# Weight preparation moved between engines and stages, and the state-space stage's u and chunk carries made in two halves of batches

**Profiler page.** The page is one execution under the profiler, slowest core; times in us unless marked ns, Lnnn a source line. Parts: engine busy times, 40 slices in busy tenths (PEclk is TensorE's granted clock), DMA queues, the critical chain, the costliest instruction groups (busy, mean ns, idle before and its releaser), DMA issues. The chain is left out here.

```text
span 1301.4 us, 27430 instructions
## 1 busy us (share of the span) xinstructions
PE 1169.7 (90%) x7406; PEld 525.2 (40%) x7406; DVE 947.1 (73%) x2956; ACT 928.2 (71%) x1417; POOL 652.3 (50%) x1096
## 2 busy tenths in 40 slices
PE   4889999999999999948899839899979999999994
PEld 1222222322232322213566539577733444444432
DVE  5777777777777777637588877556566888888774
ACT  3979999999999999948556674355445666666664
POOL 5526656665655555334455540224233566666534
PEclk7989999999999999979899969899989999999998
DMA  5664555555555555600970003000000000000001
GB/s 157 143 123 97 106 114 103 110 107 112 108 107 105 108 106 110 118 15 1 228 237 19 1 2 130 1 0 0 1 0 1 10 9 16 16 8 17 9 17 33
DMA packets 71701, 87.97 MB, mean 68 GB/s; under 512 B 10369, under 2 KB 65191, under 8 KB 66023
## 3 DMA queue, kind: packets, MB, share of 16 engines
q1 hardware_dynamic: 69326, 85.81, 30.4%
q10 hardware_dynamic: 2296, 1.25, 0.4%
HBM read 63.84 MB, written 31.59 MB: 73 GB/s over the span
## 5 line engine op out<-in xcount | busy, mean ns | idle before, releaser
L600 ACT ACTIVATE a_probs<-a_S 128x1024 f32<-128x1024 f32 x512 | 492.3, 1035 | 61.0 <-DVE a_S L775 56.3
L775 DVE TENSOR_TENSOR a_S<-a_S,a_tables 128x256 f32<-128x256 f32 (+1 forms) x512 | 279.4, 561 | 129.3 <-PE a_S L629 124.4
L636 PE MATMUL a_O<-a_probs,a_V 128*32 128x512 f32 x2048 | 276.2, 612 | 1.7
L629 PE MATMUL a_S<-a_Qs,a_Ks 48*128 48x512 bf16 x1024 | 182.1, 388 | 34.8 <-ACT a_probs L600 29.3
L629 PEld LDWEIGHTS a_S<-a_Qs,a_Ks 48*128 48x128 bf16 x1024 | 43.6, 93 | 254.2 <-ACT a_probs L600 218.6
L2321 ACT ACTIVATE e_hid<-e_H 128x512 f32<-128x512 f32 x128 | 69.4, 594 | 48.1 <-PE e_H L2429 48.1
L2005 ACT ACTIVATE g_hid<-g_H,w_b 128x512 f32<-128x512 f32 x64 | 43.8, 687 | 57.2 <-PE g_H L2039 57.2
L481 POOL CAST w_first_parts<-a_whole 128x512 bf16<-128x512 f32 x15 | 9.1, 609 | 138.6 <-DVE a_whole L785 138.6
L2427 PE MATMUL e_H<-e_gated,w_We 64*128 64x512 f32 x256 | 73.2, 648 | 1.2 <-ACT e_hid L2321 1.2
L636 PEld LDWEIGHTS a_O<-a_probs,a_V 128*32 128x32 f32 x2048 | 40.4, 108 | 78.8 <-issue 64.8
L2438 PE MATMUL e_O<-e_hid,w_We 128*64 128x512 f32 x256 | 68.7, 609 | 0.4 <-ACT e_hid L2321 0.4
(11 more groups left out here) (431 smaller groups left out, 2466.9 us busy)
## 6 DMA issues: line engine op xcount, KB each, us to landing
a_parts_dram<-a_parts SPq DMA_DIRECT2D x62, 192.0 KB, 5.7
a_Qs<-a_parts_dram SPq DMA_DIRECT2D x60, 192.0 KB
m_taps_by_step<-h_taps SPq DMA_DIRECT2D x8, 1024.0 KB, 13.6
m_taps<-m_taps_by_step SPq DMA_DIRECT2D x8, 1024.0 KB, 5.1
a_Qs<-a_parts_dram SPq DMA_DIRECT2D x60, 128.0 KB
a_parts_dram<-w_first_parts SPq DMA_DIRECT2D x32, 192.0 KB, 2.7
a_Ks<-a_parts_dram SPq DMA_DIRECT2D x30, 192.0 KB
a_Qs<-a_parts_dram SPq DMA_DIRECT2D x68, 64.0 KB
```

The source lines that it names most:

```text
L600: act.activation(probs[n % KEPT][:], S[n % RING][:], ACT.Exp).then_inc(exped, 1)
L629: mm = pe.matmul(S[n % RING][:, par, :], Ks[p][rows, pr, kb * P:(kb + 1) * P], Qs[p][Q_OF(kb)][rows, pr, :], start=True, stop=True)
L636: mm = pe.matmul(O[VC * j:VC * (j + 1), :], V[q][:, kb, HG * g + j, :], probs[(2 * m + j // 2) % KEPT][:, j % 2, :], start=(kb == 0), stop ...
L775: v.tensor_tensor(s[:, :, where], s[:, :, where], wide, ALU.mult).then_inc(corrected, 1)
```

**Timings so far.**

| what | value |
|---|---|
| time, median of 3 | 1303.67 us (1303.56 to 1304.56) |
| the profiled execution: its own time, its span | 1303.26 us, 1301.4 us |
| busy share of the span: PE, DVE, ACT, POOL | 90%, 73%, 71%, 50% |
| TensorE clock granted over the span | 0.962 |
| the part of attention around batch B-2, 545 to 590 us: L600 on ACT, one instruction | 0.96 to 1.03 us |
| there, eight instructions of L636 on PE, at 575.54 us | 1.07 us |
| in mlp, DVE's L2062, four instructions, at 820.72 us | 0.88 us |
| swiglu's end: DVE's two reciprocals, at 755.85 and 756.32 us | 0.55 and 0.49 us |

**Computes.**

```python
x = x + layernorm(attention(layernorm(x), ...))    # 16 heads of 8
x = x + layernorm(swiglu(layernorm(x), ...))       # hidden 384
# the state-space layer with its MLP
u = rmsnorm(x_in, scale1)
s = s * dA + u_t[..., None] * dB                   # for each step t; 16 states per feature
y = einsum("bdn,dn->bd", s, C_ssm)
x1 = x_in + y + u * D_ssm
h = gelu(rmsnorm(x1, scale2) @ w1 + b1) @ w2 + b2
x = x + layernorm(x1 + h)                          # x_in = layernorm(x)
# the experts' layer
cont = sigmoid(x_in @ enc_W + enc_b) @ s2c_W + s2c_b
logits = tanh(cont @ rW1 + rb1) @ rW2 + rb2        # top 2 of 8 experts, then decode
x = x + layernorm(decoded)
```

**Patch.** In attention, `prepare_next_stage` moves from the start of POOL's body of batch B-2 to its end, behind the norms of batch B-4. In swiglu, the router's fold moves here from mlp (PE into a free bank, ACT in place of DVE for the copies), `select` is made by ACT, and the root of u's norm is taken and inverted apart from x's. In state_space, u is made in two halves of eight batches, 19 chunks of each half by DVE and 13 by ACT; PE computes the end states of one half after the other, with half the columns to an instruction, and DVE carries them per half; the reciprocal for x's norm comes behind u, POOL clears `blocks` without waiting for u, and POOL scales w1 at its end. In mlp, the fold and the scaling are gone, and DVE takes the statistics of batch 1 before the first norm.

```diff
@@ attention, POOL
             def body(t, p, first=False, ahead=True, more=True, fresh=True):
-                if isinstance(t, int) and t == B - 2:
-                    prepare_next_stage()
                 if not isinstance(t, int) or t >= 2:
                     out_norm.add_to(pool, t - 2, p)
                 if not ahead:
...
                     next_norm.invert(pool, t - 2, core.xrstd, p)
                     if not more:
                         next_norm.invert(pool, t - 1, core.xrstd, 1 - p)
+                    else:
+                        prepare_next_stage()
                     return
@@ Weights
-        step.mark(v.tensor_copy(self.select.rearrange("p k m -> p (k m)"), self.table[:, 0:PAIRS * P]))
+        v.wait_ge(self.shaped, self.SELECTED)
...
+    def take_selection(self, act):
+        act.wait_ge(*self.experts)
+        act.activation(self.select.rearrange("p k m -> p (k m)"), self.table[:, 0:self.select.shape[1] * P], ACT.Copy).then_inc(self.shaped, 1)
+
+    def take_turned(self, act, ps):
+        act.wait_ge(self.shaped, self.SELECTED)
+        act.wait_ge(self.folded, self.TURNED)
+        act.activation(self.s2cT, ps[0:self.s2cT.shape[0], 0:self.s2cT.shape[1]], ACT.Copy).then_inc(self.folded, 1)
+
+    def take_folded(self, act, ps):
         HC, M = self.s2rW.shape[1:]
+        act.wait_ge(self.folded, self.FOLDED)
+        act.activation(self.rb1[:], ps[0:64, HC * M:HC * M + 1], ACT.Identity, bias=self.rb1[:])
+        act.activation(self.s2rW.rearrange("p m k -> p (m k)"), ps[:, 0:HC * M], ACT.Copy).then_inc(self.folded, 1)
@@ swiglu, ACT, PE and DVE
+            OUT[1].read(act, B // 2)
+            W.take_selection(act)
+            W.take_turned(act, G[0])
+            W.take_folded(act, G[0])
             act.wait_ge(steps, ROOTS)
-            act.activation(roots[:], roots[:], ACT.Sqrt).then_inc(rooted, 1)
+            act.activation(uroots[:], uroots[:], ACT.Sqrt).then_inc(rooted, 1)
+            act.activation(xroots, xroots, ACT.Sqrt).then_inc(rooted, 1)
...
             down(1, B // 2)
+            W.fold_router(core, pe, G[0])
...
             v.wait_ge(rooted, 2)
-            tick.mark(v.reciprocal(core.xrstd[:, 0:B], roots[:, 0]))
-            tick.step(v.reciprocal(core.urstd[:, 0:B], roots[:, 1]))
+            tick.step(v.reciprocal(core.urstd[:, 0:B], uroots[:]))
@@ state_space, POOL
-            pool.wait_ge(dve_ready, U)
             for p in range(2):
                 pool.memset(blocks[p][:], 0.0).then_inc(zeroed, 1)
+            pool.wait_ge(dve_ready, UPPER)
...
+            pool.wait_ge(*W.mlp)
+            pool.tensor_tensor(W.w1[:], W.w1[:], W.scale2[:].to_broadcast(list(W.w1.shape)), ALU.mult)
@@ state_space, ACT
-            for b in range(B - ACT_U, B):
-                for c in range(NT):
+            for half in range(HALVES):
+                for b, c in chunks[half][DVE_CHUNKS:]:
                     op = act.activation(u[:, b, c], X[:, b, c], ACT.Identity, bias=ushift[:, b, c:c + 1],
                                         scale=core.urstd[:, b, c:c + 1])
-            op.then_inc(act_ready, 1)
+                op.then_inc(act_ready, 1)
+            act.wait_ge(dve_ready, UPPER)
@@ state_space, PE
-            pe.wait_ge(dve_ready, U)
-            pe.wait_ge(act_ready, ACT_UPPER)
-            for g in range(GROUPS):
...
+            for half in range(HALVES):
+                pe.wait_ge(dve_ready, SHIFT + half + 1)
+                pe.wait_ge(act_ready, half + 1)
+                for g in range(GROUPS):
+                    out = ends(half, g // ROWS)[:, g % ROWS]
+                    for j in range(4):
+                        d = 4 * g + j
+                        mm = pe.matmul(out[2 * N * j:2 * N * (j + 1)].rearrange("p (b c) -> p b c", b=HALF),
+                                       falls[:, d:d + 2].rearrange("p d n -> p (d n)"),
+                                       u[:, half * HALF:(half + 1) * HALF, 0:CARRY, d],
+                                       start=True, stop=True, skip_group_check=True)
+                    if g % ROWS == ROWS - 1:
+                        mm.then_inc(ends_full, 1)
@@ state_space, DVE
-            for b in range(B - ACT_U):
-                for c in range(NT):
...
+            shift_by(ushift, core.urstd)
+            for half in range(HALVES):
+                for b, c in chunks[half][:DVE_CHUNKS]:
                     op = v.tensor_scalar(u[:, b, c], X[:, b, c], core.xmean[:, b, c:c + 1], core.urstd[:, b, c:c + 1],
                                          ALU.subtract, ALU.mult)
+                op.then_inc(dve_ready, 1)
+            v.reciprocal(core.xrstd[:, 0:B], core.xrstd[:, 0:B]).then_inc(dve_ready, 1)
+            v.wait_ge(dve_ready, UPPER_ROOTS)
+            shift_by(shift, core.xrstd)
+            for half in range(HALVES):
+                of_half = slice(half * HALF * CARRY, (half + 1) * HALF * CARRY)
+                for k in range(TAKES):
+                    v.wait_ge(ends_full, half * TAKES + k + 1)
+                    g = slice(k * ROWS, (k + 1) * ROWS)
+                    tick.mark(v.tensor_tensor(state[:, g, of_half], ends(half, k),
+                                              flt.coef[:, g].unsqueeze(2).to_broadcast([P, ROWS, HALF * CARRY]), ALU.mult))
+                tick.settle()
...
+                for c in range(1, CARRY):
+                    tick.step(v.tensor_tensor(fading, by_chunk[:, :, :, c - 1],
+                                              flt.fade[:].unsqueeze(2).to_broadcast([P, GROUPS, HALF]), ALU.mult))
+                    tick.step(v.tensor_tensor(by_chunk[:, :, :, c], by_chunk[:, :, :, c], fading, ALU.add))
@@ mlp, PE and DVE
-            W.fold_router(core, pe, folding)
-            pe.wait_ge(scaled, 1)
...
             power.squares_of(v, 0, Y[:, 1])
-            v.wait_ge(*W.mlp)
-            v.tensor_scalar(w1[:], w1[:], s2[:], None, ALU.mult).then_inc(scaled, 1)
-            W.take_turned(v, folding)
+            power.moments_of(v, 1, Y[:, 2], only_stats=True)
             rms_norm_first()
-            W.take_folded(v, folding)
-            power.squares_of(v, 1, Y[:, 2])
+            power.squares_of(v, 1)
             take_T(0, 0)
```

More of the change, by code:

```diff
@@ L179, in moments_of, with squares_of @@
         v.scalar_tensor_tensor(self.var4[:, k], spread, 4.0 / D, square, ALU.mult, ALU.add).then_inc(self.steps, 1)
-    def squares_of(self, v, u, src):
+    def squares_of(self, v, u, src=None):
         at = lambda n: u * self.MEASURE + (self.start + n)
         st, diff, spread, square = self.st[:, u], self.diff[:, u], self.spread[:, u], self.square[:, u]
-        for c in range(self.core.NT):
-            op = v.bn_stats(st[:, c], src[:, c])
-        op.then_inc(self.steps, 1)
+        if src is not None:
+            for c in range(self.core.NT):
+                op = v.bn_stats(st[:, c], src[:, c])
+            op.then_inc(self.steps, 1)
         v.wait_ge(self.steps, at(1))
@@ L1073, in make_constants @@
         self.made = made.n
-    SHAPED = 25
+    SELECTED, SHAPED = 1, 25
     def shape_biases(self, nc, ctx, v, scratch):
@@ L1083, in shape_biases @@
         rest = picked = scratch[:, 0:HH + M + 2 * D]
-        step = Tally(v, self.shaped)
+        step = Tally(v, self.shaped, start=self.SELECTED)
         v.wait_ge(*self.experts)
-        step.mark(v.tensor_copy(self.select.rearrange("p k m -> p (k m)"), self.table[:, 0:PAIRS * P]))
+        v.wait_ge(self.shaped, self.SELECTED)
         step.step(v.tensor_copy(part[0], self.biases[:]))
@@ L1103, in shape_biases @@
         step.settle()
-        assert step.n == self.SHAPED
+        assert step.start + step.n == self.SHAPED
     TURNED, TAKEN, FOLDED, MERGED = range(1, 5)
@@ L1118, in fold_router @@
         pe.matmul(ps[0:64, HC * M:HC * M + 1], self.rW1[:], self.s2cb[0:M], start=True, stop=True).then_inc(self.folded, 1)
[L1120 to L1125, removed]
+    def take_selection(self, act):
[6 more added lines that the diff above has]
+    def take_folded(self, act, ps):
         HC, M = self.s2rW.shape[1:]
-        v.wait_ge(self.folded, self.FOLDED)
-        v.tensor_tensor(self.rb1[:], ps[0:64, HC * M:HC * M + 1], self.rb1[:], ALU.add)
-        v.tensor_copy(self.s2rW.rearrange("p m k -> p (m k)"), ps[:, 0:HC * M]).then_inc(self.folded, 1)
+        act.wait_ge(self.folded, self.FOLDED)
+        act.activation(self.rb1[:], ps[0:64, HC * M:HC * M + 1], ACT.Identity, bias=self.rb1[:])
+        act.activation(self.s2rW.rearrange("p m k -> p (m k)"), ps[:, 0:HC * M], ACT.Copy).then_inc(self.folded, 1)
     def load(self, nc, eng, n):
@@ L1452, in swiglu @@
         mean, var = (sb(n, [P, B, NT]) for n in ("mean", "var"))
-        roots = sb("roots", [P, 2, B, NT])
+        uroots, xroots = sb("uroots", [P, B, NT]), core.xrstd[:, 0:B]
         out = Norm(core, ctx, "f_out", core.yst[:, 1:B + 1], affine=False)
@@ L1707, in _ @@
             moments(v, tick, core.xst[:], core.xmean[:, 0:B], var[:], mean[:])
```

(43 more changed lines are left out.)

**After the run.** The kernel now needs 1.4% less time.

The changed kernel takes 1286.93 us, median of four runs (1281.34 to 1288.58), where the kernel before took 1304.12 us (1303.56 to 1306.04) beside it: a ratio of 0.9858 with a 95% interval of 0.9826 to 0.9890. That is 17.2 us less. The profiled execution of the changed kernel took 1288.58 us, with a span of 1286.7 us; it is the slowest of the four.

What follows compares the result with a forecast made beforehand. It took attention around the first change as bound by ACT's L600, stalled by another's wait; 1303.7 - 17.0 - 0.1 - 0.9 = 1285.7 us, set at 1285.2 us, 8 times in 10 between 1281.0 and 1288.5 us.

Steps and rivals of the forecast that it cites:

- Attention: Around the first change in attention: DVE's 15.3 us wait goes, plus 1.7 us of slow running after the stall; -17.0 us.
- Swiglu's end: At the end of swiglu: one reciprocal leaves the chain while ACT takes the fold in its idle time; -0.6 us.
- The end states: In state_space: each half costs PE nearly the whole 8.08 us, 8.1 and then 6.9 us.
- The forecast +1.2 us to the first taps: In state_space: 5.2 + 15.0 us for half of u and both end-state halves replace 10.88 + 8.08 us; +1.2 us.
- PE's wait of 0.70 us for the blocks: In state_space: this wait goes, as half of the carries is done early; -0.7 us.
- mlp's start: In mlp: the copy at 823.89 us loses DVE and PE work ahead of it; -0.9 us.
- ends that might be cheaper: In state_space: if end states cost less with half the columns, up to 4 us more go; forecast set at 1285.2 us.

**Why the prediction was right, and where it was off.**

The main cause is a queue order in attention. POOL's sums for batch B-4, for which DVE waits in the body of batch B-2, stood behind casts that waited for a transfer of swiglu's weights. DVE was idle for 15.29 us, ACT for 15.54 us. With the preparation moved behind the sums, and nothing else changed, the kernel took 1288.39 us against 1304.88 us (ratio 0.9876, 0.9858 to 0.9893); with all of the change but this move it took 1304.57 us (1.000, 0.9975 to 1.0024). The transfer itself is as long as it was, 7 us from its issue to the cast: it was never needed so early.

Point by point:

- **Attention, forecast -17.0 us (15.3 us of waiting and 1.7 us of slow work behind it): right.** The stretch from the issue of the weights to swiglu's last product went from 194.2 to 177.4 us, -16.8 us; in a second pair of traces -16.0 us. It is the wait of 15.3 us and about 1.5 us of slower work behind it: eight products took 1.94 us after the stall, 1.06 us without it. A stretch of 17 us at the lower clock of 1.2 GHz, which began 2 to 5 us after PE had fallen idle and outlasted PE's idle time by 4 to 6 us, is there in all three traces with the stall and absent in the five without it.
- **Swiglu's end, forecast -0.6 us: right.** From the last product to the first u it is 13.9 us, was 14.5 us: one reciprocal fewer in front of the next stage.
- **The end states: a mis-sized term, on a wrong rule.** I had expected that PE's time per instruction follows the width of the weights and not the columns that stream through, so that a half would cost as much as the whole: 8.1 + 6.9 = 15.0 us. The two halves took 12.4 us from the first product to the taps. With the same weights and half the columns, an instruction took 18 ns of busy time in place of 31.6 ns, so each half cost 4.5 and 4.9 us; the rest is idle time. Three idle times of 2.8 us in sum each end 1.3 to 1.4 us after a transfer of instructions has landed, which points to PE waiting for instructions, of which the halves need twice as many; no run tested it. The forecast +1.2 us to the first taps was -1.4 us; with u, end states and carries in one part, all else as changed, the taps come 0.6 us later than in halves, so about 0.6 us of the 1.4 us belong to the halves. The Trainium skill, on its page "TensorE: Matmul & The Clock Gate", section "LDWEIGHTS (loading the stationary operand)", says that loading weights takes time by their columns alone. By that a half would cost as much as the whole; the busy times of 4.5 and 4.9 us against 8.1 us don't agree, so loading the weights did not set the time here.
- **PE's wait of 0.70 us for the blocks, forecast to go since half of the carries is done early: wrong, it grew to 1.55 us.** I took a carry of half the elements to be half as long. Beside POOL it took 1.1 to 1.2 us, where the whole had taken 1.1 to 1.6 us; so the carries gave only 0.6 us. And DVE's copies behind them, which I had left as they were, now ran beside POOL, which ended its last norm and then scaled w1: the first rises come 2.9 us after the first copy, where they came 1.5 us after it. With POOL held back until the carries were done, a carry took 0.5 us, and the wait was gone. Holding POOL back then slowed DVE's next work: from the taps to mlp's first g_H only 0.5 us were left.
- **mlp's start, forecast -0.9 us: right.** From the rises to the first g_H, which includes the copy of the first transposed batch, it is 38.8 us, was 39.8 us. Its first eight products took another 1.0 us less, 5.73 us in place of 6.68 us, which I had not forecast; in the second pair of traces it was only 0.2 us (6.33 and 6.49 us).
- **Not forecast: 2.6 to 3.3 us at the lower clock.** In the first trace of the changed kernel they were lost in the experts' stage (granted clock 0.79 over its first 40 us, and 328.9 us from its first product to the last e_H in place of 325.6 us), in the second in state_space (41.4 us from the rises to g_H in place of 38.8 us). The two traces of the kernel before lost them at neither place. In the first trace that took back all of the 3.2 us that swiglu's end, state_space and mlp's start had gained (0.6 + 1.4 - 0.8 + 1.0 + 1.0 us). Four of the five traces with mlp's new start have 0.79 to 0.83 in the experts' stage, and none of the three with the old start, so the change may make this loss likelier; whether it does, and what decides on the place, is open.

The sum was 1285.7 us, set at 1285.2 us for ends that might be cheaper, and 1286.93 us was measured. That attention would make nearly the whole gain was foreseen for the right reason. That the total came within 2 us is in part luck: the end states cost 2.6 us less than forecast, the wait for the blocks was 1.5 us longer, and the lower clock took back what the smaller parts had gained.

**What to carry to other kernels.**

An in-order queue makes everything behind a wait as late as the wait itself: look for the engine whose small job holds up the others, see what stands in front of that job, and move what waits for a distant transfer behind what others need now. Read what an idle engine waited for to its end: here DVE's row named POOL, and only POOL's own row named the transfer. And before halving a piece of work to start the next engine sooner, check what shares a resource with it; here an operation of half the size took 1.15 us beside a busy neighbour and 0.5 us without it. Look at what becomes of the neighbour's work too: the scaling of w1, moved out of mlp's start, helped to slow the copies that PE waited for (4.33 us with it, 3.60 us without it, 2.92 us with POOL idle).

**What the runs showed of the hardware.**

- A DVE operation over 128x256 with both inputs in SBUF took 0.50 to 0.54 us with POOL idle and 1.1 to 1.2 us with POOL at work on tiles in SBUF. DVE's eight copies of 32x384 took 2.92 us with POOL idle, 4.33 us beside two POOL operations and 8.16 us beside POOL operations throughout: the cost moves with POOL's work, it doesn't vanish.
- PE's wait in front of the rises was 0.70 us in both traces of the kernel before, and the products behind it ran at the full clock (2.87 us for 16). In the five other traces with a wait, of 1.39 to 2.25 us, the products were slow in two: 4.24 us after 1.87 us, and 5.49 us after 2.25 us; but 2.87 us after 1.87 us in another. The lower clock was seen only after the longer waits, and not after each.
- PE instructions with weights of 128x32 in f32 took 31 to 35 ns each with 48 columns (8.01 to 8.89 us for 256), and 18 to 19 ns of busy time with 24 columns, 21 to 28 ns with the idle time between them.
- In all four traces with 512 such instructions of 24 columns PE fell idle three times for 0.25 to 1.33 us and went on 1.2 to 1.5 us after a 16 KB transfer of instructions had landed; in the four with 256 instructions of 48 columns it did not fall idle.
